# Beta of the first chunk: broadcast through memory, or spread by TensorE from diagonal matrices

### What is the reference?

```python
def layer(x, adj, W, a):                      # called twice: layer 0, layer 1
    mu = mean(x, -1); var = var(x, -1)
    h = maximum((x - mu) / sqrt(var + 1e-5), 0.0)
    Wh = einsum('bnf,fo->bno', h, W)          # (8, 2048, 256)
    f1, f2 = Wh @ a[:256], Wh @ a[256:]
    e = leaky_relu(f1[:, :, None] + f2[:, None, :], 0.2)
    e = where(adj == 0, -large, e)            # (8, 2048, 2048)
    h_prime = einsum('bij,bjo->bio', softmax(e, -1), Wh)
    return x + (h_prime if layer == 0 else elu(h_prime))
```

### What does the change do?

In the opening only, ScalarE makes four diagonal matrices from the identity and the first four columns of `beta_c`; TensorE multiplies ones with each, which leaves beta of chunk 0 on all partitions in a PSUM bank, and VectorE copies it to `beta_b`. The opening's load on SyncE's queue covers chunks 1 and 2 only. `factors` is split, the rows of the mean go into `mean_rows`. In ScalarE's opening the order is now diagonals, mean rows, first pair of `v_hi`, first `g_hi`, and behind these `spread` (which keeps `beta_r` for the store), `beta_rest` and the later pairs; before, `spread` came first and `g_hi` behind `beta_rest`. VectorE makes the first edges ahead of the first `v_lo`.

```diff
--- before.py
+++ after.py
@@ -143,11 +143,16 @@
 
         lead_h = [banks[t][:, :].rearrange("p (k i) -> p k i", k=K2) for t in range(2)]
         lead_w = [banks[2 + t] for t in range(2)]
+        lead_beta = banks[TC]
+        diag = g_full[:, 1, 0, :].rearrange("p (t i) -> p t i", t=TC)
         lead_col = [expy[:, i, :].rearrange("p (k i) -> p k i", k=K2) for i in range(2)]
 
         setup_dma = [sem(f"setup_dma{n}") for n in range(2)]
         consts_made = sem("consts_made")
         wcat_made = sem("wcat_made")
+        diag_made = sem("diag_made")
+        beta_spread = sem("beta_spread")
+        beta_first = sem("beta_first")
         vconst_made = sem("vconst_made")
         x_loaded = [sem(f"x_loaded{i}") for i in range(XS)]
         adj_loaded = [sem(f"adj_loaded{c}") for c in range(NC)]
@@ -274,9 +279,9 @@
                 sp.wait_ge(beta_kept, n + 1)
                 sp.dma_start(scratch, beta_r[:, :]).then_inc(beta_stored, 16)
                 sp.wait_ge(beta_stored, 16 * (n + 1))
-                lot = 3 * TC
-                sp.dma_start(beta_b[:, 0:lot * P],
-                             scratch[0:lot, :].rearrange("t p -> (t p)").partition_broadcast(P)).then_inc(beta_in_012, 16)
+                lot = slice(TC if isinstance(n, int) and n == 0 else 0, 3 * TC)
+                sp.dma_start(beta_b[:, P * lot.start:P * lot.stop],
+                             scratch[lot, :].rearrange("t p -> (t p)").partition_broadcast(P)).then_inc(beta_in_012, 16)
 
             def phase(ph):
                 nxt = ph.next
@@ -384,7 +389,10 @@
                 m, i = kt // 2, kt % 2
                 if kt == 0:
                     dve.wait_ge(adj_loaded[c], 16 * PIECES * (ph.graph + 1))
-                    dve.wait_ge(beta_in_012 if c < NC - 1 else beta_in_3, 16 * (ph.p + 1))
+                    if ph.first and c == 0:
+                        dve.wait_ge(beta_first, 1)
+                    else:
+                        dve.wait_ge(beta_in_012 if c < NC - 1 else beta_in_3, 16 * (ph.p + 1))
                     dve.wait_ge(factors_made, ph.p + 1)
                 if i == 0:
 
@@ -564,9 +572,11 @@
             reduce(0)
             top(0)
             arguments(0)
-            values_rest(0, 0)
+            dve.wait_ge(beta_spread, 1)
+            nc.vector.tensor_copy(beta_b[:, 0:CH], lead_beta[:, :]).then_inc(beta_first, 1)
             for i in range(2):
                 edge_weights(first, 0, i)
+            values_rest(0, 0)
             for m in range(1, STEPS - REST_AT):
                 values_rest(0, m)
             program(dve, phase)
@@ -611,6 +621,9 @@
                 nc.scalar.activation(r_col[:, ph.odd, :], f2_rel[:], ACT.Exp, scale=1.0 - SLOPE)
                 nc.scalar.activation(v_col[:], f2_rel[:], ACT.Exp, scale=SLOPE)
                 nc.scalar.activation(beta_c[:], f1_top[:], ACT.Exp, scale=SLOPE - 1.0).then_inc(factors_made, 1)
+
+            def mean_rows(ph):
+                n = ph.p
                 act.wait_ge(reduced, 2 * n + 2)
                 for k in range(K2):
                     ins = nc.scalar.activation(hmean_b[:, k, :], ones[:], ACT.Copy, scale=htot[:, k:k + 1])
@@ -704,6 +717,7 @@
                     if ph.next is not None:
                         if s == EXP_AT:
                             factors(ph.next)
+                            mean_rows(ph.next)
                         if s == SPREAD_AT:
                             spread(ph.next)
                         if s >= HIGH_AT:
@@ -718,10 +732,15 @@
                 if t >= 2:
                     tile_keep(first, t - 2, 1)
             factors(first)
+            act.wait_ge(factors_made, 1)
+            for t in range(TC):
+                nc.scalar.activation(diag[:, t, :], ident_f[:], ACT.Copy,
+                                     scale=beta_c[:, t:t + 1]).then_inc(diag_made, 1)
+            mean_rows(first)
+            values_high(0, 0)
+            edge_high(first, 0)
             spread(first)
-            values_high(0, 0)
             beta_rest(0)
-            edge_high(first, 0)
             for m in range(1, STEPS - HIGH_AT):
                 values_high(0, m)
             program(act, phase)
@@ -830,6 +849,10 @@
             pe.wait_ge(vconst_made, 1)
             maximum_turn(0)
             maximum_spread(0)
+            pe.wait_ge(diag_made, TC)
+            for t in range(TC):
+                ins = nc.tensor.matmul(lead_beta[:, P * t:P * t + P], ones[:], diag[:, t, :], start=True, stop=True)
+            ins.then_inc(beta_spread, 1)
             spread(first)
             program(pe, phase)
 
```

### Where does the old version spend its time?

How to read it: one execution, slowest core, us unless ns; L and a number is a source line. 1 busy time by engine, 2 the same in 40 slices (tenths; PEclk the granted TensorE clock), 3 DMA queues, 4 the chain that set the end, 5 groups by cost and what they waited for, 6 DMA issues and landing times.

```text
span 1947.3 us, 44415 instructions
## 1 busy us (share of the span) xinstructions
PE 1833.1 (94%) x13952; PEld 1761.9 (90%) x13952; DVE 1723.3 (89%) x2883; ACT 1251.0 (64%) x3057; POOL 709.1 (36%) x1162
## 2 busy tenths in 40 slices
PE   5799999999999999999999999999999999999997
PEld 3799998989999899998999989899998999999897
DVE  2789989898888988989898898989989899898997
ACT  5656656686566855668566675666656667576754
POOL 5543506344053431625326152361623515163000
PEclk8899999999999999999999999999999999999999
DMA  7654013540135501355014440154202461000100
GB/s 130 93 63 85 1 33 50 61 98 24 35 50 61 106 16 38 51 60 117 2 44 60 71 92 2 48 75 66 77 2 54 69 82 62 2 23 12 44 23 33
DMA packets 74572, 102.96 MB, mean 53 GB/s; under 512 B 5696, under 2 KB 53568, under 8 KB 74304
## 3 DMA queue, kind: packets, MB, share of 16 engines
q0 software_dynamic: 18432, 33.56, 18.3%
q1 hardware_dynamic: 53568, 62.01, 10.2%
q10 hardware_dynamic: 2304, 4.20, 0.8%
HBM read 183.50 MB, written 16.91 MB: 103 GB/s over the span
## 4 chain that ended last, share of the span: by engine, by line
PE 70%; DVE 15%; issue 8%; DMA 4%; ACT 2%; DVEq 1%; POOL 0%; ACTq 0%; SPq 0%
PE acc L796 19%; PE acc L798 18%; PE acc L797 18%; PE ps_w L756 10%; DVE g_lo L408 6%; DVE g_full L392 5%; DMA x_in<-in_x 3%; PE ps_h L744 2%; ACT g_hi L652 1%; PE acc L756 1%; DVE stat L422 1%; DVE expy L497 1%; DVE v_lo L453 0%; DMA beta_b<-beta_rows 0%; DVE xres L502 0%
## 5 line engine op out<-in xcount | busy, mean ns | idle before, releaser
L796 PE MATMUL acc<-v_hi,g_hi 128*128 128x258 f32 x4096 | 1213.1, 296 | 88.1 <-DVE g_lo L408 73.4
L798 PE MATMUL acc<-v_hi,g_lo 128*128 128x258 f32 x4096 | 1167.5, 285 | 0.0
L797 PE MATMUL acc<-v_lo,g_hi 128*128 128x258 f32 x4096 | 1165.0, 284 | 0.0
L652 ACT ACTIVATE g_hi<-g_full 128x1024 fp32r<-128x1024 f32 x512 | 542.9, 1060 | 583.7 <-PE acc L798 531.5
L796 PEld LDWEIGHTS acc<-v_hi,g_hi 128*128 128x128 f32 x4096 | 783.1, 191 | 114.0 <-DVE g_lo L408 66.4
L392 DVE SCALAR_TENSOR_TENSOR g_full<-beta_b,r_col,adj_t 128x512 f32<-128x512 f32 x1024 | 740.8, 746 | 67.4 <-DMA x_in<-in_x 22.0
L797 PEld LDWEIGHTS acc<-v_lo,g_hi 128*128 128x128 f32 x4096 | 784.2, 191 | 2.1
L798 PEld LDWEIGHTS acc<-v_hi,g_lo 128*128 128x128 f32 x4096 | 782.2, 191 | 0.0
L408 DVE TENSOR_TENSOR g_lo<-g_full,g_hi 128x1024 fp32r<-128x1024 f32 x512 | 626.4, 1223 | 102.2 <-ACT g_hi L652 95.1
L346 POOL TENSOR_TENSOR vareps<-moment,eps 128x1 f32<-128x1 f32 x256 | 131.2, 513 | 784.4 <-DVE moment L428 782.8
L756 PE MATMUL ps_w<-wcat,hcol 128*128 128x258 f32 x960 | 248.4, 381 | 0.0
(11 more groups left out here) (60 smaller groups left out, 1107.4 us busy)
## 6 DMA issues: line engine op xcount, KB each, us to landing
adj_t<-in_adj POOLq DMA_DIRECT2D x128, 256.0 KB, 9.0
xres<-in_x SPq DMA_DIRECT2D x32, 512.0 KB, 8.0
out_x<-xres SPq DMA_DIRECT2D x32, 512.0 KB, 6.1
x_in<-in_x SPq DMA_DIRECT2D x112, 128.0 KB, 3.3
beta_b<-beta_rows SPq DMA_DIRECT2D x16, 768.0 KB, 5.0
beta_b<-beta_rows ACTq DMA_DIRECT2D x16, 256.0 KB, 3.4
wcat<-in_L_gnn_W SPq DMA_DIRECT2D x2, 256.0 KB, 6.4
g_full<-in_L_gnn_a SPq DMA_DIRECT2D x2, 256.0 KB, 7.7
```

The lines of the kernel that those rows point to most:

```text
L652: nc.scalar.activation(g_hi[:, s % GS, :, :], g_full[:, s % GS, :, :], ACT.Copy).then_inc(g_hi_made, 1)
L796: nc.tensor.matmul(acc(c, t)[:, 0:FW], hi, v_hi[:, kt, :], start=(kt == 0), stop=False)
L797: nc.tensor.matmul(acc(c, t)[:, 0:FW], hi, v_lo[:, kt, :], start=False, stop=False)
L798: ins = nc.tensor.matmul(acc(c, t)[:, 0:FW], lo, v_hi[:, kt, :], start=False, stop=(kt == T - 1))
```

### How long did it take before?

| what | value |
|---|---|
| time, median of 3 runs | 1948.39 us (1946.18 to 1952.57) |
| profiled execution: its own time | 1949.07 us |
| profiled execution: span | 1947.3 us |
| PE busy | 1833.1 us (94%) |
| DVE busy | 1723.3 us (89%) |
| ACT busy | 1251.0 us (64%) |
| PE, busy tenths in 40 slices | 5799999999999999999999999999999999999997 |
| granted clock of PE, tenths, same slices | 8899999999999999999999999999999999999999 |

### What was predicted before the run?

TensorE was taken to set the pace from its first matmul, after an opening bound by beta's memory round trip; a first matmul near 56.4 instead of 62.04 us gains 5.6 us, giving 1942.8 us, range 1938.5 to 1947.0.

### What happened to the run time?

Run time stayed within half a per cent, down by 0.43%.

The kernel took 1939.24 us (median of 9 runs, 1937.55 to 1940.62) against 1948.1 us before (9 runs, 1944.23 to 1952.57): a ratio of 0.9957, 95% interval 0.9948 to 0.9966, or 8.9 us, by the interval 6.6 to 10.1 us. The profiled execution took 1937.55 us, with a span of 1935.6 us.

A forecast was written before the change was run, and what follows sets the result against it.

The forecast's parts named there:

- The opening's sum: Opening: diagonal copies end near 40 us, four matmuls (2.08 us) at 42.1, VectorE's copy (0.69 us) at 42.8.
- The wait that keeps half of the gain: ScalarE's opening: next v_hi pair stands behind the store wait, going on near 51.3 us instead of 56.92; 5.6 us gained.
- The store's size: Opening: beta's store starts near 45.5 us and takes 5.35 again; a store of 2 us would give 3 us more.
- The strongest risk named: Opening: late store meets adjacency loads, takes 11 us or more; TensorE starts at 62 us or later, time 1949 us.
- The step that failed: Behind the first matmul: everything moves with it, as later loads follow the program's progress; 5.6 us gained, time 1942.8 us.
- The chances: Whole kernel's time: faster by over 0.3% 0.46, within 0.3% 0.50, slower 0.04.

### Why was the prediction right in direction and short in size?

**The cause of the gain.** The main cause is the earlier first matmul: beta of the first chunk no longer goes through memory, and TensorE starts at 56.05 instead of 62.04 us. This is 6.0 us of the 8.9 us measured (1948.1 to 1939.24, ratio 0.9957, interval 0.9948 to 0.9966). Two runs bear it out. In the changed kernel, a first matmul 5.05 us earlier still (by moving ScalarE's wait for the store of beta behind its other work) made it 5.3 us faster. In the old kernel, a first matmul put back by 6.78 us with idle copies made it 7.2 us slower (4.3 to 9.0 by the interval). So a shift of the first matmul arrives at the end about one for one. A third run is less exact: with idle copies that put its first matmul back by 5.4 us the changed kernel became 3.4 us slower.

**The opening's sum held.** It was forecast that the diagonals, four matmuls and a copy would put beta on all partitions at 42.8 us; the copy ended at 43.1. The store was forecast to start at 45.5 and to take its old 5.35 us; it started at 45.91 and took 4.51. The first matmul was forecast at 56.4 and came at 56.05; a shorter store made up for its later start. The terms were taken from neighbouring rows of like shape: the four matmuls, forecast by a pair with as many columns, took 2.08 us as that pair had.

**The wait that keeps half of the gain held too.** The first edges came 11.3 us earlier and the first matmul only 6.0, because ScalarE issues the chunk 3 load behind a wait for the store, and the next values stand behind that wait in its order: it sat 4.8 us there. With that wait moved behind the values the first matmul came at 51.00 us and the kernel took 1933.98 us. The reordering inside the change even costs the opening a little: with ScalarE's old order and beta still from TensorE the first matmul came at 54.68 us, though the time, 1937.82 us, can't be told from the change's.

**The store's size.** The strongest risk named was a late store that meets the adjacency loads for 11 us; it took 4.51 us. It does meet them: in the opening of the kernel before the same store took 5.4 us to land, and in the body 1.4 us. The issues of beta_rows in the DMA view of the kernel before, from 0 to 62 us and from 513.6 to 636.4 us (KB, us to landing):

```profile
beta_rows<-beta_r SPq DMA_DIRECT2D x1, 8.0 KB, 5.4
...
beta_rows<-beta_r SPq DMA_DIRECT2D x1, 8.0 KB, 1.4
```

The Trainium skill, in "DMA: Bandwidth & Descriptors", section "Queues, rings and completion order", says that each DMA engine takes turns between the queues it has work for, packet by packet. A small store beside a long load is delayed, by that, but not held to the load's end; the trace agrees in the size (5.4 us beside 2 MB of adjacency that was issued before it and landed until 58.6 us, while the store landed at 44.8), and does not show the turns.

**The step that failed.** It was assumed that everything behind the first matmul moves with it and nothing else changes, which made 5.6 us and 1942.8. The measured time is 3.6 us lower. The first matmul was 0.35 us better than forecast, and the old kernel's median is 0.3 us lower over nine runs (1948.1 us) than over the three that the forecast started from (1948.39). The rest, some 3 us, is the body: with the changed opening it is shorter, though its code is the same. With the first matmul put back to 61.49 us the changed kernel still took 1942.65 us beside 1946.53 us for the old one, a ratio of 0.9977 (0.9968 to 0.9987), and only 0.55 us of those 3.9 us is start. The first matmul of the old opening itself lay between 61.13 and 62.27 us in three traces, so the 3 us are good to about 1 us.

**What stays open.** Why the body is shorter was not found. Two things differ in nine traces, five with the new opening and four with the old one. VectorE waits for x tiles 17.2 to 18.6 us in six loop iterations with the new opening, and 19.9 to 21.2 us with the old one. And from its first matmul on TensorE is at half clock for a shorter time: 25.9 to 35.4 us (30.4 in the mean) with the new opening and 29.9 to 39.2 us (36.3) with the old one. The second is the likelier carrier. From the first to the last matmul of the loop the five are 2.7 us shorter in the mean, and of this only 0.5 us is idle time of TensorE and 2.2 us its busy time for the same 13,848 matmuls. Ten executions of the changed kernel with its start put back also have a mean granted clock of 0.9850, fourteen of the old kernel 0.9838, which is worth at most 2.3 us (an estimate: the difference, times the kernel's 1943 us). No run changed the clock or the waits by themselves, single traces of the two groups overlap, and two traces of the old kernel are 3.3 us apart, so neither is shown to be the cause.

Some causes of the shorter waits are excluded. It is not the start (the old kernel started later keeps 19.9 us), not the semaphores' numbers (the old kernel with three more names keeps 20.6 us and its time, ratio 1.0004), not the shorter load of beta in the opening (with the load whole again the changed kernel has 17.4 us and 1939.21 us).

The chances leaned the wrong way by a little: within 0.3% was held likelier than faster by more, and the change is faster by 0.43%.

### What carries over to other kernels?

A wait taken off the critical path pays only up to the next wait that stands in some engine's order: after removing a round trip, look for in-order waits for its remains (here ScalarE's for the store, worth 5 us more), and move them behind work that does not need them. Here a serial opening was summed from rows of like shape to within half a microsecond, and in a kernel whose main engine is busy 94% of the time the shift arrived at the end, about one for one; what the body did besides was still a third of a small gain, so put the start back artificially before the whole difference is credited to it. Where the body differs, split the main engine's time into busy and idle before a shorter wait on another engine is credited.

### What did the runs show of the hardware?

- The granted clock rose at different delays behind the first matmul: 2.98 to 5.97 us in nine traces, and 4.03, 3.84 and 5.97 us in three with the same opening. The Trainium skill, in "TensorE: Matmul & The Clock Gate", section "Part 1: The HAM clock gate (the "warmup" mystery)", calls the lowered clock the default that activity releases; the trace agrees, at 0.50 while TensorE idles ahead of its first matmul and for these microseconds after.
- An 8 KB store to memory took 1.4 us to land in the body and 4.5 to 5.4 us beside the adjacency loads of the opening.
- Nine traces of kernels with the same loop fall into two groups by their waits for x (17.2 to 18.6 and 19.9 to 21.2 us), by an edit that lies wholly ahead of the loop.
- The same 13,848 matmuls took 1802.2 to 1807.1 us of busy time in these nine traces, and the granted clock was at half for 25.9 to 39.2 us between the first matmul and the last one of the loop; the longer that time, the longer the busy time, with small exceptions.
